# Expert layers: second matmul reads its weights in place at a register address, instead of from a copied tile

## Chip, cores and metric

One core of a Trainium2 chip runs the whole program. The metric is device time in microseconds of one execution.

## Reference

The model has six stages on 2048 tokens of 128 features: an expert layer, a state-space layer with an MLP, the same expert layer again, a soft expert layer, two delta-attention layers, and the soft expert layer again. The change touches the first and third stage, which are the same function:

```python
def _L0_ffn_ref(x, gate_w, gate_b, w1, b1, w2, b2):       # 8 experts, top 2, D = 128, H = 512
    gates = xf @ gate_w.T + gate_b
    weights, indices = jax.lax.top_k(gates, TOP_K)
    weights = jax.nn.softmax(weights, axis=-1)
    for e in range(NUM_EXPERTS):
        w_e = jnp.sum(weights * (indices == e), axis=-1, keepdims=True)
        h = jax.nn.gelu(xf @ w1[e] + b1[e], approximate=False)
        out = out + w_e * (h @ w2[e] + b2[e])
...
x = x + 0.5 * _L0_ffn_ref(_layernorm(x), ...)
```

## The kernel before

An expert stage first computes the gates, picks two experts per token, and sorts the 4096 (token, expert) pairs by expert on the chip. Each expert's pairs are padded to whole tiles of 128 rows, at most `NT` = 39 tiles per stage; `expert_of[j]` in SBUF holds the expert of tile j as an integer. Since the expert of a tile is known only at run time, something must be addressed through a register.

All weights of the eight experts lie in SBUF in `experts`, one row of `WROW` = 1156 f32 columns per partition and expert: w1 (512), w2 (512), b1 (4), b2 (128). The tile loop then runs over j = 0..38, spread over five engines. Each engine has its own program order, and semaphores join them:

- GpSimd (POOL) issues two indirect DMAs per tile: `gather(j + 4)` (L477) fetches 128 token rows from `expert_rows` into `xg`, and `scatter(j)` (L481) writes the tile's result to `expert_outs`. `gather` waits for the transpose that frees its buffer, `scatter(j)` for the result of tile j. Order on POOL: gather(j+4), scatter(j), gather(j+5), ...
- VectorE (DVE), per j: `fetch(j + 2)` waits for tile j-1 to be finished (`y_done`, `y_ready`), loads the expert number into a register (`value_load`), and copies that expert's whole row into one of three buffers `wcur` (L396); `tile_in(j + 2)` (L402) copies the transposed tokens out of PSUM; `tile_out(j)` (L408) adds b2 to the result.
- TensorE (PE), per j: `turn_tile(j + 2)` (L544), `g1(j + 1)` (L552, four matmuls with w1 from `wcur`), `g2(j)` (L561, four accumulating matmuls with w2 from `wcur`). In the profile each f32 matmul of these is two weight loads and two matmuls, so g1 and g2 show as x8 each. g1 waits for `w_ready` (the copy) and `xt_tile`, g2 for `hf_ready` of ScalarE and for `y_ready` of tile j-2.
- ScalarE (ACT): four Gelus per tile (L462), with b1 from `wcur`.

`moe_dve`, `moe_act`, `moe_pool`, `moe_pe` and `moe_sp` below are these five programs. SyncE loads the weights into `experts` ahead of the loop.

Of the kernel before, what the change touches and what calls it, by code (L numbers as in the profile page):

```python
# [7 lines left out]
P = 128  # L8
# [3 lines left out]
CH = JT * P  # L12
E = 8
# [8 lines left out]
HK = 4  # L22
NT = 2 * T + E - 1
NTP = 40
WROW = 2 * CH + HK + P

F32 = mybir.dt.float32
F32R = mybir.dt.float32r
I32 = mybir.dt.int32
# [8 lines left out]
def program(nc, A, out):  # L38
    with ExitStack() as ctx:
# [7 lines left out]
        bank = [ctx.enter_context(nc.psum_tensor(f"bank{i}", [P, CH], F32)) for i in range(8)]  # L47
# [81 lines left out]
        def flat_units(at, n):  # L129
            return flat_arena[:, at:at + n]  # L130

        experts = flat_units(0, E * WROW).rearrange("p (e r) -> p e r", e=E)
        wcur = flat_units(19 * CH, 3 * WROW).rearrange("p (q r) -> p q r", q=3)
        hf = flat_units(26 * CH, 2 * CH).rearrange("p (q n) -> p q n", q=2)
        xg, xgT, yo = (flat_units((28 + z) * CH, CH).rearrange("p (q d) -> p q d", d=P) for z in range(3))
        xT_gate = arena[:, 31:35, :]
# [11 lines left out]
        rows_i, expert_of = (tiny[:, 168 + 40 * z:208 + 40 * z] for z in range(2))  # L148
# [154 lines left out]
        def moe_dve(S, k):  # L303
# [83 lines left out]
            def fetch(j):  # L387
                if j == 0:
                    nc.vector.wait_ge(*S("w_loaded", 16 * 3 * E))
                    nc.vector.wait_ge(*S("w_bias", 1))  # L390
                    nc.vector.wait_ge(*S("expert_ready", 1))
                if j >= 3:
                    nc.vector.wait_ge(*S("y_done", j - 2))
                    nc.vector.wait_ge(*S("y_ready", j - 2))
                e = nc.vector.value_load(expert_of[0:1, j:j + 1].bitcast(I32), min_val=0, max_val=E - 1)
                nc.vector.tensor_copy(wcur[:, j % 3, :], experts[:, bass.ds(e, 1), :].squeeze(1)).then_inc(S["w_ready"], 1)  # L396

            def tile_in(j):
                nc.vector.wait_ge(*S("x_turned", j + 1))
# [4 lines left out]
            def tile_out(j):  # L404
                nc.vector.wait_ge(*S("y_done", j + 1))
                if j >= 4:
                    nc.vector.wait_ge(*S(f"put{j % 4}", 16 * (j // 4)))
                nc.vector.tensor_tensor(yo[:, j % 4, :], bank[2 + j % 2][:, 0:P], wcur[:, j % 3, 2 * CH + HK:],  # L408
                                        ALU.add).then_inc(S["y_ready"], 1)

            for j in range(2):
# [29 lines left out]
        def moe_act(S, k):  # L441
            if k == 0:
                nc.scalar.wait_ge(bias_step, 1)
                nc.scalar.activation(gw[:], bank[7][:, 0:E], ACT.Copy).then_inc(bias_step, 1)
            for c in range(C):
                nc.scalar.wait_ge(*S("xt_turned", c + 1))
                nc.scalar.activation(xT_gate[:, c, :], bank[c][:], ACT.Copy).then_inc(S["xt_ready"], 1)
            if k == 0:
                biases_act()
                nc.scalar.wait_ge(bias_step, 4)  # L450
            else:
                nc.scalar.wait_ge(*S("xt_ready", C))
            nc.scalar.activation(experts[:, :, 2 * CH:2 * CH + HK], b1T.rearrange("p (e m) -> p e m", e=E),
                                 ACT.Copy).then_inc(S["w_bias"], 1)
            nc.scalar.wait_ge(*S("logits_ready", 1))
            nc.scalar.activation(row(5), row(4), ACT.Exp).then_inc(S["exp_ready"], 1)
            for j in range(NT):
                if j >= 2:
                    nc.scalar.wait_ge(*S("y_done", j - 1))
                nc.scalar.wait_ge(*S("h_done", j + 1))  # L460
                for m in range(HK):
                    nc.scalar.activation(hf[:, j % 2, m * P:(m + 1) * P], bank[j % 2][:, m * P:(m + 1) * P], ACT.Gelu,  # L462
                                         bias=wcur[:, j % 3, 2 * CH + m:2 * CH + m + 1]).then_inc(S["hf_ready"], 1)
                if k == 0 and j == 12:
                    slots_act()

# [31 lines left out]
        def moe_pe(S, k):  # L498
            if k == 0:
                nc.tensor.wait_ge(s_gate, 32)  # L500
                nc.tensor.transpose(bank[7][:, 0:E], gwraw[:], ident[0:E, 0:E]).then_inc(bias_step, 1)

            def turn(c):
                for j in range(JT):
                    t = JT * c + j
                    nc.tensor.wait_ge(*S("xh_ready", t + 1))
                    ins = nc.tensor.transpose(bank[c][:, j * P:(j + 1) * P], XH[:, t, :], ident[:])
                ins.then_inc(S["xt_turned"], 1)

            def gates(c):  # L510
                nc.tensor.wait_ge(*S("xt_ready", c + 1))
                for j in range(JT):
                    t = JT * c + j
                    ins = nc.tensor.matmul(bank[4][:, t * E:(t + 1) * E], xT_gate[:, c, j * P:(j + 1) * P], gw[:],
                                           start=True, stop=True)
                return ins

            turn(0)
            nc.tensor.wait_ge(bias_step, 2)
            for c in range(1, C):  # L520
                turn(c)
                gates(c - 1)
            gates(C - 1).then_inc(S["gates_done"], 1)
            if k == 0:
                biases_pe()
            nc.tensor.wait_ge(s_route, 8)
            nc.tensor.wait_ge(*S("picked", 1))
            nc.tensor.matmul(bank[6][:, 0:P], lower[:], chosen, start=True, stop=True)
            nc.tensor.matmul(bank[6][:, P:2 * P], ones[:].to_broadcast([P, P]), chosen, start=True,
                             stop=True).then_inc(S["ranked"], 1)  # L530
            for h in range(2):
                nc.tensor.wait_ge(*S("hot_ready", h + 2))
                if h == 0 and k == 0:
                    nc.tensor.wait_ge(bias_step, 4)
                for n in range(h * T, h * T + T):
                    ins = nc.tensor.matmul(bank[7][:, 0:2 * NTP], hot_s[:, n, :],
                                           hot_j[:, n].rearrange("p z j -> p (z j)"), start=(n == 0), stop=(n == 2 * T - 1))
            ins.then_inc(S["hot_done"], 1)

            def turn_tile(j):  # L540
                nc.tensor.wait_ge(*S(f"got{j % 4}", 16 * (j // 4 + 1)))
                if j >= 2:
                    nc.tensor.wait_ge(*S("xt_tile", j - 1))
                nc.tensor.transpose(bank[4 + j % 2][:, 0:P], xg[:, j % 4, :], ident[:]).then_inc(S["x_turned"], 1)  # L544

            def g1(j):
                nc.tensor.wait_ge(*S("w_ready", j + 1))
                nc.tensor.wait_ge(*S("xt_tile", j + 1))
                if j >= 2:
                    nc.tensor.wait_ge(*S("hf_ready", HK * (j - 1)))  # L550
                for m in range(HK):
                    ins = nc.tensor.matmul(bank[j % 2][:, m * P:(m + 1) * P], wcur[:, j % 3, m * P:(m + 1) * P],  # L552
                                           xgT[:, j % 2, :], start=True, stop=True)
                ins.then_inc(S["h_done"], 1)

            def g2(j):
                if j >= 2:
                    nc.tensor.wait_ge(*S("y_ready", j - 1))
                for m in range(HK):
                    nc.tensor.wait_ge(*S("hf_ready", HK * j + m + 1))  # L560
                    ins = nc.tensor.matmul(bank[2 + j % 2][:, 0:P], hf[:, j % 2, m * P:(m + 1) * P],  # L561
                                           wcur[:, j % 3, CH + m * P:CH + (m + 1) * P], start=(m == 0), stop=(m == HK - 1))
                ins.then_inc(S["y_done"], 1)

            turn_tile(0)
            turn_tile(1)
            g1(0)
            for j in range(NT):
                if j + 2 < NT:
                    turn_tile(j + 2)  # L570
                if j + 1 < NT:
                    g1(j + 1)
                g2(j)
                if k == 0 and j == 11:
                    slots_pe()

        def moe_sp(S, k):
            w1, w2 = A["L0_ffn_w1"], A["L0_ffn_w2"].rearrange("e (m h) d -> e h m d", h=P)

            def load(e):  # L580
                nc.sync.dma_start(experts[:, e, 0:CH], w1[e]).then_inc(S["w_loaded"], 16)
                nc.sync.dma_start(experts[:, e, CH:2 * CH].rearrange("p (m d) -> p m d", d=P), w2[e]
                                  ).then_inc(S["w_loaded"], 16)
                nc.sync.dma_start(experts[:, e, 2 * CH + HK:], A["L0_ffn_b2"][e:e + 1, :].to_broadcast([P, P])
                                  ).then_inc(S["w_loaded"], 16)

            for c in range(C):
# [1197 lines left out]
```

## Time and profile before

| | |
|---|---|
| median of 3 runs | 902.04 us (901.8 to 903.1) |
| the profiled execution | 902.63 us |
| its span in the trace | 900.9 us |
| mean granted TensorE clock, as a share of full | 0.852 |
| first gather of the first expert loop, start of its last scatter | 40.24 us, 153.61 us |
| first gather of the second expert loop, start of its last scatter | 293.52 us, 405.63 us |
| DVE copies of weights (L396) | 78, 61.4 us |

The two expert loops take about 114 and 113 us of the 901. The other stages have no expert tiles, and do not use `experts` or `wcur`. Busy time of POOL counts the two DMA instructions, but not the fixed time between two of them, which shows as idle time put down to "issue".

### The profile page before, as it was taken

What the parts mean: (1) busy time and instruction counts of PE and PEld (TensorE: products, weight loads), DVE (VectorE), ACT (ScalarE), POOL (GpSimd) and SP (SyncE); (2) the same over time, 40 slices, a digit from 0 to 9 for tenths busy, and PEclk for the clock granted to TensorE, in tenths of its full rate; (3) what the DMA queues carried; (4) which work ended last, traced back from release to release, by engine and by line L of the source; (5) the groups of instructions that cost most, each with busy time, mean ns of one, the idle gap of its engine ahead of it and who ended that gap; (6) DMA issues with size and microseconds to landing.
All of it is one profiled execution on the core that took longest, in us unless ns stands there. A gap on an engine that the chain in (4) does not pass through costs nothing.

```text
span 900.9 us, 11056 instructions
## 1 busy us (share of the span) xinstructions
PE 619.1 (69%) x3404; PEld 492.3 (55%) x3404; DVE 558.6 (62%) x1435; ACT 348.5 (39%) x957; POOL 365.3 (41%) x442
## 2 busy tenths in 40 slices
PE   4187776068792677770499996257777768389997
PEld 4176775045572666670377884134444444267787
DVE  5655443848877444446699134988877783499612
ACT  1044443043531344441365523255444534156640
POOL 3167776441560677764500003544444431350000
PEclk9999999559685899995699996658888778679999
DMA  7821111200034111114102000000000000100301
GB/s 206 251 71 48 48 47 45 91 1 0 27 122 156 39 49 46 51 43 146 47 1 75 20 1 0 0 1 0 0 1 1 0 0 1 47 1 1 94 1 47
DMA packets 41104, 41.12 MB, mean 46 GB/s; under 512 B 5108, under 2 KB 30230, under 8 KB 41046
## 3 DMA queue, kind: packets, MB, share of 16 engines
q1 hardware_dynamic: 36054, 30.19, 10.8%
q0 software_dynamic: 4992, 10.23, 3.6%
q8 instruction: 28, 0.46, 0.2%
q14 instruction: 30, 0.25, 0.1%
HBM read 30.05 MB, written 10.35 MB: 45 GB/s over the span
## 4 chain that ended last, share of the span: by engine, by line
PE 33%; DVE 29%; POOL 18%; issue 8%; DMA 6%; ACT 5%; DVEq 0%; SPq 0%; ACTq 0%; POOLq 0%
POOL arena L477 7%; POOL expert_outs L481 7%; DMA arena<-expert_rows,arena 4%; DVE nmax L955 4%; PE bank L1154 3%; PE bank L1125 3%; PE bank L1140 3%; PE bank L494 2%; PE bank L1598 2%; PE bank L1105 2%; DVE XH L282 2%; PE bank L1599 2%; PE bank L1583 2%; PE bank L496 2%; PE bank L495 2%
## 5 line engine op out<-in xcount | busy, mean ns | idle before, releaser
L462 ACT ACTIVATE arena<-bank,arena 128x128 f32<-128x128 f32 x312 | 89.2, 368 | 162.3 <-PE bank L552 162.3
L477 POOL DMA_INDIRECT arena<-expert_rows,arena x78 | 85.3, 1094 | 75.5 <-DVE arena L384 52.4
L396 DVE COPY arena<-arena 128x1156 f32 x78 | 61.4, 787 | 63.4 <-DVE arena L408 52.8
L481 POOL DMA_INDIRECT expert_outs<-arena x78 | 84.2, 1080 | 34.7 <-issue 21.3
L552 PE MATMUL bank<-arena 128*128 128x128 f32 x624 | 86.7, 284 | 1.4 <-DVE arena L396 0.9
L561 PE MATMUL bank<-arena 128*128 128x128 f32 x624 | 82.1, 275 | 0.0
L552 PEld LDWEIGHTS bank<-arena 128*128 128x128 f32 x624 | 78.9, 198 | 2.3 <-DVE arena L396 2.3
L561 PEld LDWEIGHTS bank<-arena 128*128 128x128 f32 x624 | 76.0, 192 | 0.0
L256 POOL TENSOR_SCALAR rs<-mv 128x4 f32<-128x4 f32 x28 | 6.6, 237 | 166.9 <-DVE mv L240 166.9
L544 PE MATMUL bank<-ident,arena 128*128 128x128 f32 x78 | 26.1, 335 | 56.7 <-DMA arena<-expert_rows,arena 55.1
L1019 ACT ACTIVATE arena<-bank,nmax 128x512 f32<-128x512 f32 x64 | 43.5, 690 | 31.5 <-DVE nmax L955 31.5
L408 DVE TENSOR_TENSOR arena<-bank,arena 128x128 f32<-128x128 f32 x78 | 22.6, 290 | 50.2 <-PE bank L561 49.9
L1606 PE MATMUL bank<-wd,arena 128*128 128x128 f32 (+1 forms) x192 | 37.2, 380 | 22.9 <-DVE arena L1356 22.9
L1606 PEld LDWEIGHTS bank<-wd,arena 128*128 128x128 f32 (+1 forms) x192 | 35.4, 288 | 29.7 <-DVE arena L1356 29.7
L1425 ACT ACTIVATE arena<-bank,vcols 128x512 f32<-128x512 f32 x24 | 16.5, 686 | 85.6 <-PE bank L1574 85.6
L544 PEld LDWEIGHTS bank<-ident,arena 128*128 128x128 f32 x78 | 11.2, 143 | 70.0 <-DMA arena<-expert_rows,arena 69.8
L955 DVE TENSOR_REDUCE nmax<-bank 128x1 f32<-128x512 f32 x64 | 43.4, 691 | 7.1 <-PE bank L496 6.9
L1501 POOL TENSOR_SCALAR ssq<-ssq 128x4 f32<-128x4 f32 x20 | 4.1, 206 | 98.1 <-ACT WE L1420 98.0
L990 DVE TENSOR_SCALAR arena<-bank,vcols 128x256 f32<-128x256 f32 x16 | 7.7, 484 | 52.8 <-PE bank L1140 52.8
L1583 PE MATMUL bank<-qkvb,arena 128*128 128x392 f32 x64 | 31.8, 632 | 11.8 <-ACT th L1437 9.4
L1105 PE MATMUL bank<-ident,arena 128*128 128x128 f32 x256 | 36.4, 281 | 2.2 <-DVE hl L980 1.8
L1041 ACT ACTIVATE arena<-bank,vcols 128x256 f32<-128x256 f32 x64 | 26.6, 477 | 21.0 <-PE bank L1125 20.9
(289 smaller groups left out, 1579.7 us busy)
## 6 DMA issues: line engine op xcount, KB each, us to landing
arena<-in_L_ffn_w_dram SPq DMA_DIRECT2D x56, 256.0 KB, 4.5
expert_rows<-XH SPq DMA_DIRECT2D x16, 256.0 KB, 5.2
arena<-expert_outs SPq DMA_DIRECT2D x8, 512.0 KB, 6.5
arena<-expert_rows,arena POOLq DMA_INDIRECT x78, 2.7
expert_outs<-arena POOLq DMA_INDIRECT x78, 2.3
X<-in_L_attn_x_dram SPq DMA_DIRECT2D x4, 256.0 KB, 3.3
arena<-in_L_ffn_b_dram SPq DMA_DIRECT2D x16, 64.0 KB, 5.1
wraw<-in_L_ffn_w_dram SPq DMA_DIRECT2D x4, 256.0 KB, 7.3
```

What stands on the lines that cost most here:

```text
L396: nc.vector.tensor_copy(wcur[:, j % 3, :], experts[:, bass.ds(e, 1), :].squeeze(1)).then_inc(S["w_ready"], 1)
L462: nc.scalar.activation(hf[:, j % 2, m * P:(m + 1) * P], bank[j % 2][:, m * P:(m + 1) * P], ACT.Gelu, bias=wcur[:, j % 3, 2 * CH + m:2 * CH ...
L477: nc.gpsimd.indirect_dma_start(xg[:, j % 4, :], None, xrows[k], rows_of(j, rows_in)).then_inc(S[f"got{j % 4}"], 16)
L481: nc.gpsimd.indirect_dma_start(yrows[k], rows_of(j, rows_i), yo[:, j % 4, :], None).then_inc(S[f"put{j % 4}"], 16)
L544: nc.tensor.transpose(bank[4 + j % 2][:, 0:P], xg[:, j % 4, :], ident[:]).then_inc(S["x_turned"], 1)
L552: ins = nc.tensor.matmul(bank[j % 2][:, m * P:(m + 1) * P], wcur[:, j % 3, m * P:(m + 1) * P], xgT[:, j % 2, :], start=True, stop=True)
L561: ins = nc.tensor.matmul(bank[2 + j % 2][:, 0:P], hf[:, j % 2, m * P:(m + 1) * P], wcur[:, j % 3, CH + m * P:CH + (m + 1) * P], start=(m = ...
L955: nc.vector.tensor_reduce(nmax[:, b, k:k + 1], bank[k % 4][:], AX_X, ALU.max, negate=True).then_inc(S["nm_ready"], 1)
L1019: nc.scalar.activation(dst, bank[k % 4][:], ACT.Exp, bias=nmax[:, b, k:k + 1], accum_out=sums[:, b, k:k + 1]).then_inc(S["exp_done"], 1)
L1105: ins = nc.tensor.transpose(turn_bank(b, j)[:, k * P:(k + 1) * P], src[:, 4 * (b % 2) + k, (j % 4) * P:(j % 4 + 1) * P], ident[:])
L1583: nc.tensor.matmul(bank[4 + t % 2][:, 0:3 * P + H], hT[:, t * P:(t + 1) * P], qkvb[:, n // JT, :], start=True, stop=True).then_inc(D5["qkv ...
L1606: ins = nc.tensor.matmul(bank[2][:, t * P:(t + 1) * P], gact[0:w, m, t * P:(t + 1) * P], wd[0:w, n // JT, m, :], start=(m == 0), stop=(m = ...
```

## The change

The copy takes only 644 of the 1156 columns: w1, b1 and b2. The rows of `experts` are laid out anew so that these are adjacent (w1, b1, b2, then w2), and `wcur` shrinks to 644 columns per buffer. `g2` no longer reads w2 from `wcur`: TensorE loads the expert number of the tile into a register of its own, once per tile, and its four matmuls take their moving operand straight from `experts` at that register's address. Before the loop TensorE waits for the weights and for `expert_of`.

```diff
+WCUR = CH + HK + P
@@
-        wcur = flat_units(19 * CH, 3 * WROW).rearrange("p (q r) -> p q r", q=3)
+        wcur = flat_units(19 * CH, 3 * WCUR).rearrange("p (q r) -> p q r", q=3)
@@ fetch(j), VectorE
-                nc.vector.tensor_copy(wcur[:, j % 3, :], experts[:, bass.ds(e, 1), :].squeeze(1)).then_inc(S["w_ready"], 1)
+                nc.vector.tensor_copy(wcur[:, j % 3, :], experts[:, bass.ds(e, 1), 0:WCUR].squeeze(1)).then_inc(S["w_ready"], 1)
@@ g2(j), TensorE
                 if j >= 2:
                     nc.tensor.wait_ge(*S("y_ready", j - 1))
+                e = nc.tensor.value_load(expert_of[0:1, j:j + 1].bitcast(I32), min_val=0, max_val=E - 1)
                 for m in range(HK):
                     nc.tensor.wait_ge(*S("hf_ready", HK * j + m + 1))
                     ins = nc.tensor.matmul(bank[2 + j % 2][:, 0:P], hf[:, j % 2, m * P:(m + 1) * P],
-                                           wcur[:, j % 3, CH + m * P:CH + (m + 1) * P], start=(m == 0), stop=(m == HK - 1))
+                                           experts[:, bass.ds(e, 1), WCUR + m * P:WCUR + (m + 1) * P].squeeze(1),
+                                           start=(m == 0), stop=(m == HK - 1))
                 ins.then_inc(S["y_done"], 1)
 
+            nc.tensor.wait_ge(*S("w_loaded", 16 * 3 * E))
+            nc.tensor.wait_ge(*S("expert_ready", 1))
             turn_tile(0)
             turn_tile(1)
```

The offsets of b1 and b2 change with the layout, in the loads of SyncE, in ScalarE's bias and in `tile_out`; the number and sizes of these instructions stay as they are.

## Rows read from the trace of the kernel before

**Rows 1.** The page's costliest groups: line, engine, shapes, count, busy, mean ns, idle before

```profile
L477 POOL DMA_INDIRECT arena<-expert_rows,arena x78 | 85.3, 1094 | 75.5 <-DVE arena L384 52.4
L396 DVE COPY arena<-arena 128x1156 f32 x78 | 61.4, 787 | 63.4 <-DVE arena L408 52.8
L481 POOL DMA_INDIRECT expert_outs<-arena x78 | 84.2, 1080 | 34.7 <-issue 21.3
```

**Rows 2.** One line's instructions (L477, L481, L396): duration in ns, min/median/max

```profile
L477 POOL DMA_INDIRECT arena<-expert_rows,arena x78: 941/974/1561, 40.2 to 396.6; - x78
...
L481 POOL DMA_INDIRECT expert_outs<-arena x78: 968/990/1570, 50.5 to 405.6; - x78
...
L396 DVEq FUSED_REGOPS  x78: 57/57/65, 40.2 to 400.3; - x78
L396 DVE COPY arena<-arena x78: 753/764/1011, 40.3 to 400.4; 128x1156 f32 x78
```

**Rows 3.** Timeline of one tile: start, us, engine, line, count, idle before

```profile
102.45 0.29 DVE L408 TENSOR_TENSOR arena<-bank,arena 128x128 f32<-128x128 f32 x1 [0.74 <-PE bank L561]
...
103.14 0.33 PE L544 MATMUL bank<-ident,arena 128*128 128x128 f32 x1 [0.74 <-DMA arena<-expert_rows,arena]
103.21 0.97 PEld L552 LDWEIGHTS bank<-arena 128*128 128x128 f32 x8
103.23 1.22 POOL L477 DMA_INDIRECT arena<-expert_rows,arena  x1 [0.30 <-issue]
...
103.56 0.76 DVE L396 COPY arena<-arena 128x1156 f32 x1 [0.83 <-DVE arena L408]
104.10 0.97 PEld L561 LDWEIGHTS bank<-arena 128*128 128x128 f32 x8
...
104.75 0.99 POOL L481 DMA_INDIRECT expert_outs<-arena  x1 [0.30 <-issue]
...
106.05 1.26 POOL L477 DMA_INDIRECT arena<-expert_rows,arena  x1 [0.30 <-issue]
```

**Rows 4.** Timeline of POOL: first and last of the 139 loop rows, and one late start

```profile
50.49 1.43 POOL L481 DMA_INDIRECT expert_outs<-arena  x1 [3.39 <-DVE arena L408]
...
110.18 1.40 POOL L481 DMA_INDIRECT expert_outs<-arena  x1 [0.30 <-issue]
...
397.92 0.99 POOL L481 DMA_INDIRECT expert_outs<-arena  x1 [0.31 <-issue]
```

**Rows 5.** Timeline of DVE: the copy that meets POOL's instruction of 110.18

```profile
109.95 0.76 DVE L396 COPY arena<-arena 128x1156 f32 x1 [0.83 <-DVE arena L408]
```

**Rows 6.** DVE groups by shape: two sizes of one kind of SBUF-to-SBUF instruction

```profile
L963 DVE TENSOR_SCALAR arena<-arena,sums 128x512 f32<-128x512 f32 x32 | 13.4, 483 | 0.3
...
L289 DVE TENSOR_SCALAR XH<-U,rs 128x128 f32<-128x128 f32 x16 | 3.5, 281 | 0.1
```

**Rows 7.** Timeline of DVE, first tiles: the copies of tiles 1 and 2

```profile
45.29 0.77 DVE L396 COPY arena<-arena 128x1156 f32 x1 [0.45 <-issue]
45.97 0.28 DVE L402 COPY arena<-bank 128x128 f32<-128x128 f32 x1
46.21 0.76 DVE L396 COPY arena<-arena 128x1156 f32 x1
```

**Rows 8.** Timeline of PE while it never waits: one whole tile

```profile
302.25 0.27 PE L544 MATMUL bank<-ident,arena 128*128 128x128 f32 x1
302.36 1.06 PE L552 MATMUL bank<-arena 128*128 128x128 f32 x8
303.25 1.06 PE L561 MATMUL bank<-arena 128*128 128x128 f32 x8
304.14 0.27 PE L544 MATMUL bank<-ident,arena 128*128 128x128 f32 x1
```

**Rows 9.** Timeline, end of the first loop: PE waits for the copy, then works on

```profile
149.68 0.97 PEld L552 LDWEIGHTS bank<-arena 128*128 128x128 f32 x8 [0.24 <-DVE arena L396]
...
150.56 1.87 PEld L561 LDWEIGHTS bank<-arena 128*128 128x128 f32 x16
```

**Rows 10.** Stretches of 10 us: busy time per engine (x instructions), clock, DMA, GB/s

```profile
110.00:120.00 10.00, 7.68 (x63) 6.92 (x62) 5.13 (x12) 4.57 (x16) 7.69 (x8) 1.00 0.14 46
...
330.00:340.00 10.00, 7.74 (x64) 6.98 (x62) 4.83 (x12) 4.57 (x16) 7.87 (x8) 1.00 0.15 47
```

More of the change, by code:

```diff
@@ L407, in tile_out @@
                     nc.vector.wait_ge(*S(f"put{j % 4}", 16 * (j // 4)))
-                nc.vector.tensor_tensor(yo[:, j % 4, :], bank[2 + j % 2][:, 0:P], wcur[:, j % 3, 2 * CH + HK:],
+                nc.vector.tensor_tensor(yo[:, j % 4, :], bank[2 + j % 2][:, 0:P], wcur[:, j % 3, CH + HK:],
                                         ALU.add).then_inc(S["y_ready"], 1)
@@ L452, in moe_act @@
                 nc.scalar.wait_ge(*S("xt_ready", C))
-            nc.scalar.activation(experts[:, :, 2 * CH:2 * CH + HK], b1T.rearrange("p (e m) -> p e m", e=E),
+            nc.scalar.activation(experts[:, :, CH:CH + HK], b1T.rearrange("p (e m) -> p e m", e=E),
                                  ACT.Copy).then_inc(S["w_bias"], 1)
@@ L462, in moe_act @@
                     nc.scalar.activation(hf[:, j % 2, m * P:(m + 1) * P], bank[j % 2][:, m * P:(m + 1) * P], ACT.Gelu,
-                                         bias=wcur[:, j % 3, 2 * CH + m:2 * CH + m + 1]).then_inc(S["hf_ready"], 1)
+                                         bias=wcur[:, j % 3, CH + m:CH + m + 1]).then_inc(S["hf_ready"], 1)
                 if k == 0 and j == 12:
@@ L581, in load @@
                 nc.sync.dma_start(experts[:, e, 0:CH], w1[e]).then_inc(S["w_loaded"], 16)
-                nc.sync.dma_start(experts[:, e, CH:2 * CH].rearrange("p (m d) -> p m d", d=P), w2[e]
+                nc.sync.dma_start(experts[:, e, WCUR:WROW].rearrange("p (m d) -> p m d", d=P), w2[e]
                                   ).then_inc(S["w_loaded"], 16)
-                nc.sync.dma_start(experts[:, e, 2 * CH + HK:], A["L0_ffn_b2"][e:e + 1, :].to_broadcast([P, P])
+                nc.sync.dma_start(experts[:, e, CH + HK:WCUR], A["L0_ffn_b2"][e:e + 1, :].to_broadcast([P, P])
                                   ).then_inc(S["w_loaded"], 16)
```

## The prediction

> **What bounds the kernel now.** I read the costliest groups first, then the ten-microsecond stretches of the two expert loops, then the timeline of single tiles. By busy share TensorE leads the loops: 7.7 of 10 us, with VectorE at 5 [rows 10]. But TensorE waits in each tile, and what it waits for is the token rows' DMA (0.74 us idle before the transpose) [rows 3]. That DMA is issued by POOL, and POOL has no wait: it is busy 7.7 to 7.9 us of 10 with 8 instructions, and before each stands the same 0.30 us put down to issue [rows 3, 10]. 8 × 0.30 = 2.4 us and 7.7 us fill the stretch. So POOL's two indirect DMAs set the pace, and everything else follows them. A tile costs 106.05 − 103.23 = 2.82 us there [rows 3].
>
> How short could it be? The medians of the two are 0.97 and 0.99 us [rows 2], so 0.97 + 0.99 + 2 × 0.30 = 2.56 us per tile. The means are longer, 1.094 and 1.080 [rows 1]: 0.12 + 0.09 = 0.21 us a tile, × 78 tiles = 16.4 us. The late ones show why. The gather of 103.23 takes 1.22 us, and a weight copy ran from 103.56 to 104.32: the gather ends 0.13 us behind the copy [rows 3]. The scatter of 110.18 takes 1.40 us; the copy ran 109.95 to 110.71, and the scatter ends 0.87 us behind it, so it got no further than its first 0.1 us before the copy was over [rows 4, 5]. POOL is held by the running copy in two places: near its start and near its end. Instructions that no copy touches there keep their 0.97 or 0.99. I read the 139 of them that start from 50.49 to 397.92 us inside the loops [rows 4]: those over their usual length are over by 15.9 us in sum, and each is met by a copy. This is the quantity the change can act on, since the copy is what it shortens.
>
> **The shorter copy.** 1156 columns take 0.76 us [rows 2]. Two sizes of another SBUF-to-SBUF instruction give the slope: (483 − 281) / (512 − 128) = 0.53 ns a column [rows 6]. 512 columns fewer: 0.76 − 0.27 = 0.50 us. Bounds: in proportion, 0.76 × 644 / 1156 = 0.43; on a line from the 512-column row of 0.48 to the copy, 0.54. I take 0.50, nearest to an SBUF copy's own slope. VectorE's own saving, 78 × 0.27 = 21 us of busy time, buys nothing directly: VectorE waits in every tile (0.74 us before `tile_out`) [rows 3].
>
> **What POOL gets back.** A copy that ends 0.27 us earlier takes up to 0.27 us off the hold. If the copies kept their places relative to POOL, I subtract 0.26 from each of the 139 excesses and stop at zero: 3.4 of 15.9 us remain, a gain of 12.5. If the places were at random, chance of meeting and length of hold both scale with the copy: (0.50 / 0.76)² = 0.43 remains, a gain of 16.4 × 0.57 = 9.3 us. They are not fixed, since a faster POOL moves TensorE, which moves the copy. I take 10. Bounds: 16.4 us if no hold is left; near 0 if the new rhythm puts each copy's end where it hurts.
>
> **The register load on TensorE.** No TensorE load stands in the trace; VectorE's is the nearest. From the end of `tile_out` to the copy are 0.83 us [rows 3], which hold the answer to its own semaphore, the load and one register operation of 0.057 us [rows 2]. Does an engine work on meanwhile? On VectorE it does: the copy of 46.21 starts while the `tile_in` of 45.97 still runs, with no idle, so its load ran under the work ahead of it [rows 7]. On TensorE the load of g2(j) stands behind g1(j+1), whose matmuls take 0.89 us until g2 [rows 8], and behind a transpose that waits 0.74 us for DMA [rows 3]. The expert number is long there. If TensorE hands its instructions on before it runs them, the load lies under g1 fully or nearly; I take 0.15 us exposed a tile, bounds 0 and 0.83. The four matmuls' addresses may cost a register operation each, or one for each of the eight instructions: 0.23 to 0.46 us, in a stretch of 0.97 us of weight loads [rows 3], so under them.
>
> Is there room? Without any wait TensorE does a whole tile in 304.14 − 302.25 = 1.89 us [rows 8]. With 0.15 it is 2.04, against POOL's new 2.56 to 2.7. The result comes later by the same 0.15, and for it too there is room: the scatter of 104.75 can have used at the latest the result that `tile_out` finished at 102.45 + 0.29 = 102.74, 2.0 us earlier [rows 3]. So in the middle of the loops this costs nothing. Without cover it would cost its full length on the tiles where POOL waits: filling the pipeline, and the last three, whose weight loads follow each other closely [rows 9]. About five tiles a loop × 2 × 0.15 = 1.5 us. Against that, TensorE waited 0.24 us for a copy at the end of the first loop [rows 9]; that goes, and a like piece at the start: −0.5 in all. Queued behind the load are g2 and then the next transpose, and POOL's gather waits for a transpose four tiles before it, which has run long ago.
>
> A rule of the Trainium skill bears on this (Advanced Engine Details and Errata, Sequencer Loop): engine instructions go into a queue and wait there, and while the sequencer carries out a control instruction further ones can be queued. By it the engine goes on with what it was handed, as VectorE's rows show [rows 7], and exposure would be 0 in place of 0.15: 1.5 us less. A rule that speaks against the change is in TensorE: Matmul & The Clock Gate, step 2, Decode and dispatch: decoded in the sequencer's own code a matmul costs some 62 ns. No run here shows whether a register address forces that; by it g2's eight would issue in 0.5 us, less than they take to run, and the sum would not move.
>
> **The rest at nothing.** The two new waits of TensorE lie before the first transpose. The copy of tile 0 waits for the same two things and for more, and g1(0) waits for that copy, so they come from under work that is there; the copy of tile 1 already runs at 45.29 [rows 7]. Loads, biases and `tile_out` keep count and size; the stages after the loops don't touch these tiles.
>
> **Sum.** −10 + 1.5 − 0.5 = −9.0 us on the profiled 902.6, 893.6; the median shown is 0.6 lower: 893.0.
>
> **Rivals.** A measurement here tells 0.2% (1.8 us) from no change.
>
> (a) Forecast, POOL stays the bound and loses most of its holds: 888 to 898, 0.58.
>
> (b) The holds vanish nearly all, nothing exposed: 902 − 16.4 = 886, 0.09. For it: 81 of the 139 have no hold over 0.03 us already.
>
> (c) Rhythm eats the gain: the shorter copy still ends in POOL's held places, as the copies follow POOL by way of gathers and transposes. Gain 0 to 4 us: 898 to 902, 0.14. Against it: the holds now are spread from 0.1 to 0.6 us, no one lock.
>
> (d) The other side, slower: TensorE becomes the bound. It decides from the point where its tile exceeds 2.8 us, that is where load and address operations add over 0.91 to its 1.89 [rows 8]. If the load starts only after g1 has run, and its addresses are not hidden: 1.89 + 0.83 + 3 × 0.057 = 2.89, (2.89 − 2.80) × 78 = +7: 909. With an operation for each of eight instructions, 1.89 + 0.83 + 7 × 0.057 = 3.12: +25, 927. For it: in each tile the load stands between two bursts that are back to back now [rows 8]. Against it: VectorE's load under running work [rows 7]. 0.19.
>
> **Numbers.** Likeliest 893. From (b)'s 886 through (a) and (c) to the lower end of (d): 886 to 907 leaves out most of (d), about 0.17. The likeliest alone: 888 to 898. Faster by over 0.2% is (a), (b) and half of (c): 0.74. Same: the rest of (c), with a sliver of (d): 0.08. Slower: 0.18.
>
> **What would show it.** The copy at 0.50 us; POOL's two means near 1.03 and 1.02 with medians unchanged and still 0.30 us issue before each; the distance of gathers near 2.68. TensorE's L561 should follow g1 with a gap up to 0.2 us, and its idle time before the transpose should shrink but stay. Wrong: a gap near 0.8 us before each L561, the idle before the transpose gone, and POOL idle for L544 or L408.

## Result and profile after

The changed kernel took 890.76 us (890.64 to 894.08, 4 runs) against 902.57 us (901.8 to 904.5, 4 runs) of the kernel before: ratio 0.988, 95% interval 0.9852 to 0.9907. A second series gave 893.07 us and 0.9902 (0.9883 to 0.9922). The forecast was 893.0, faster.

First the page's groups of the changed kernel (line numbers are one or two higher than before), which answer to [rows 1]:

```profile
L478 POOL DMA_INDIRECT arena<-expert_rows,arena x78 | 76.5, 980 | 74.6 <-DVE arena L385 51.5
L482 POOL DMA_INDIRECT expert_outs<-arena x78 | 80.2, 1028 | 38.9 <-issue 20.9
...
L397 DVE COPY arena<-arena 128x644 f32 x78 | 42.8, 548 | 64.6 <-DVE arena L409 53.7
```

POOL's two means fell from 1094 and 1080 ns to 980 and 1028, close to the 0.97 and 0.99 us of an instruction that nothing holds. The copies take 18.6 us less in all. The durations by line (ns, min/median/max), which answer to [rows 2]:

```profile
L478 POOL DMA_INDIRECT arena<-expert_rows,arena x78: 944/968/1240, 40.3 to 387.4; - x78
...
L482 POOL DMA_INDIRECT expert_outs<-arena x78: 963/987/1312, 51.7 to 395.8; - x78
...
L397 DVE COPY arena<-arena x78: 495/497/749, 40.3 to 390.7; 128x644 f32 x78
```

The medians are those of before, the longest instructions shrank from 1.56 and 1.57 us to 1.24 and 1.31. Next one tile of the timeline, which answers to [rows 3]:

```profile
97.50 0.29 DVE L409 TENSOR_TENSOR arena<-bank,arena 128x128 f32<-128x128 f32 x1 [0.20 <-PE bank L563]
97.87 0.97 POOL L478 DMA_INDIRECT arena<-expert_rows,arena  x1 [0.30 <-issue]
...
98.25 0.33 PE L545 MATMUL bank<-ident,arena 128*128 128x128 f32 x1 [0.79 <-DMA arena<-expert_rows,arena]
98.33 0.97 PEld L553 LDWEIGHTS bank<-arena 128*128 128x128 f32 x8
...
98.70 0.49 DVE L397 COPY arena<-arena 128x644 f32 x1 [0.91 <-DVE arena L409]
...
99.14 0.99 POOL L482 DMA_INDIRECT expert_outs<-arena  x1 [0.30 <-issue]
99.21 0.97 PEld L563 LDWEIGHTS bank<-arena 128*128 128x128 f32 x8
...
100.43 0.97 POOL L478 DMA_INDIRECT arena<-expert_rows,arena  x1 [0.30 <-issue]
```

The tile costs 100.43 − 97.87 = 2.56 us in place of 2.82. In this tile POOL still waits for nothing but the 0.30 of issue, and TensorE still waits for the gather (0.79 us). The second matmul's weight loads begin 99.21 − 98.33 = 0.88 us behind the first's, as before. Where did the register load go? The engine's sequencer, the part that reads its instructions and hands them on, has rows of its own (PEldq). These are the rows of that tile, asked by the line of the load (duration in ns, then start in us):

```profile
L560 PEldq TENSOR_LOAD <-arena x1: 297/297/297, 98.4 to 98.4; - x1
L560 PEldq FUSED_REGOPS  x1: 151/151/151, 98.7 to 98.7; - x1
L560 PEldq SEQ_ASSERT  x1: 18/18/18, 98.9 to 98.9; - x1
...
L563 PEldq FUSED_REGOPS  x4: 46/46/60, 99.0 to 99.4; - x4
```

The load starts at 98.4, right behind the transpose, and the first of the four address operations starts at 99.0, before the second matmul's turn at 99.21. It lies wholly under the first matmul, with 0.1 to 0.2 us to spare.

The balance of the profiled executions. I call the time that a POOL DMA instruction runs over its usual length a hold. The holds, in sum over the two loops, fell from 15.9 to 3.7 us: −12.2. From first gather to last scatter the loops went from 113.4 and 112.1 us to 108.1 and 108.7: −8.7 together. So 3.5 us came back inside. It stands in POOL's waits for a result of VectorE ahead of a scatter, which rose from 13.4 to 18.0 us over both loops. 2.1 us lie in the filling of the pipeline (the first scatter starts 11.5 and 10.3 us after the first gather, before 10.3 and 9.5), and most of the rest in one place of the second loop:

```profile
337.30 0.33 PE L545 MATMUL bank<-ident,arena 128*128 128x128 f32 x1 [2.10 <-DMA arena<-expert_rows,arena]
...
338.92 1.83 PEld L563 LDWEIGHTS bank<-arena 128*128 128x128 f32 x8
...
341.65 0.98 POOL L482 DMA_INDIRECT expert_outs<-arena  x1 [2.11 <-DVE arena L409]
```

One gather lands late, TensorE stands still for 2.1 us, its granted clock then goes to the lower level, 1.2 GHz (eight weight loads in 1.83 us in place of 0.97), the result is late, and POOL waits 2.11 us for it. Neither place belongs to the change for certain: in the second profile of the same kernel the first scatters start 10.7 and 9.1 us after the first gathers, the loops take 212.8 us together, 12.7 less than before, and the holds are 13.6 less. The span of the first profile is 11.8 us shorter, its loops 8.7. The other 3.1 lie in stages where nothing changed; executions of the kernel before differ by more than that (898 to 905 us over all series), so I give them no cause.

### The profile page after: what moved, and what is told of

It reads as the page before. It is cut to its first block, busy times and chain, and to the rows that moved or that the text cites. A ratio compares the mean times of both kernels' runs of the same rounds, so it can differ in the third digit from the quotient of the medians.

```text
span 889.1 us, 11530 instructions
## 1 busy us (share of the span) xinstructions
PE 617.4 (69%) x3404; PEld 491.5 (55%) x3404; DVE 542.9 (61%) x1435; ACT 347.9 (39%) x957; POOL 352.7 (40%) x442
## 4 chain that ended last, share of the span: by engine, by line
PE 33%; DVE 31%; POOL 16%; issue 8%; DMA 6%; ACT 6%; DVEq 0%; SPq 0%; ACTq 0%; POOLq 0%
POOL expert_outs L482 6%; POOL arena L478 5%; DVE nmax L960 4%; DMA arena<-expert_rows,arena 4%; PE bank L1159 3%; PE bank L1130 3%; PE bank L1145 3%; PE bank L1603 2%; PE bank L1110 2%; DVE XH L283 2%; PE bank L1604 2%; PE bank L553 2%; PE bank L1588 2%; PE bank L495 2%; PE bank L1611 2%
## 5 line engine op out<-in xcount | busy, mean ns | idle before, releaser
L478 POOL DMA_INDIRECT arena<-expert_rows,arena x78 | 76.5, 980 | 74.6 <-DVE arena L385 51.5
L482 POOL DMA_INDIRECT expert_outs<-arena x78 | 80.2, 1028 | 38.9 <-issue 20.9
L553 PE MATMUL bank<-arena 128*128 128x128 f32 x624 | 87.8, 286 | 1.7 <-issue 0.9
L563 PE MATMUL bank<-arena 128*128 x624 | 85.7, 282 | 0.0
L397 DVE COPY arena<-arena 128x644 f32 x78 | 42.8, 548 | 64.6 <-DVE arena L409 53.7
L553 PEld LDWEIGHTS bank<-arena 128*128 128x128 f32 x624 | 79.7, 200 | 3.0 <-DVE arena L397 2.9
L563 PEld LDWEIGHTS bank<-arena 128*128 128x128 f32 x624 | 78.3, 197 | 0.3
L545 PE MATMUL bank<-ident,arena 128*128 128x128 f32 x78 | 25.7, 330 | 44.2 <-DMA arena<-expert_rows,arena 41.3
L1611 PE MATMUL bank<-wd,arena 128*128 128x128 f32 (+1 forms) x192 | 35.6, 368 | 22.9 <-DVE arena L1361 22.9
L1588 PE MATMUL bank<-qkvb,arena 128*128 128x392 f32 x64 | 30.1, 601 | 13.3 <-ACT th L1442 10.7
L1046 ACT ACTIVATE arena<-bank,vcols 128x256 f32<-128x256 f32 x64 | 26.6, 476 | 21.0 <-PE bank L1130 20.9
```

The source lines that it names most:

```text
L478: nc.gpsimd.indirect_dma_start(xg[:, j % 4, :], None, xrows[k], rows_of(j, rows_in)).then_inc(S[f"got{j % 4}"], 16)
L482: nc.gpsimd.indirect_dma_start(yrows[k], rows_of(j, rows_i), yo[:, j % 4, :], None).then_inc(S[f"put{j % 4}"], 16)
L1588: nc.tensor.matmul(bank[4 + t % 2][:, 0:3 * P + H], hT[:, t * P:(t + 1) * P], qkvb[:, n // JT, :], start=True, stop=True).then_inc(D5["qkv ...
L1611: ins = nc.tensor.matmul(bank[2][:, t * P:(t + 1) * P], gact[0:w, m, t * P:(t + 1) * P], wd[0:w, n // JT, m, :], start=(m == 0), stop=(m = ...
```

## Experiments

The versions ran in four series, on four chips, each series beside the kernel before. "Holds" is the sum as above, from the one profiled execution. Two versions are incomplete, as the table says, and serve only to read times.

| kernel | median us | ratio to before (95%) | holds us |
|---|---|---|---|
| before, first comparison | 902.57 | | 15.9 |
| changed kernel again | 893.07 | 0.9902 (0.9883 to 0.9922) | 2.3 |
| copy of all 1156 columns | 904.89 | 1.0024 (1.0009 to 1.0040) | 16.1 |
| w2 at a fixed address (leaves out the expert choice of w2) | 889.83 | 0.9862 (0.9844 to 0.9880) | 3.6 |
| copy of 132 columns (leaves out the expert choice of w1) | 890.16 | 0.9847 (0.9815 to 0.9879) | 0.1 |
| copy on ScalarE | 890.56 | 0.9870 (0.9841 to 0.9900) | 0.1 |
| before, copy cut in two | 896.78 | 0.9939 (0.9912 to 0.9967) | 7.7 |
| before, one unused load | 907.34 | 1.0057 (1.0032 to 1.0083) | 13.5 |
| the same, again | 905.48 | 1.0032 (1.0009 to 1.0055) | 14.9 |
| before, two unused loads | 907.04 | 1.0056 (1.0037 to 1.0076) | 15.5 |
| before, five more waits | 901.77 | 0.9998 (0.9977 to 1.0019) | 15.3 |
| load ahead of the transpose | 890.35 | 0.9875 (0.9840 to 0.9909) | 2.9 |
| changed, copy cut in two | 893.32 | 0.9906 (0.9881 to 0.9932) | 1.3 |

**The changed kernel again.** No edit.

> The changed kernel once more, as the level against which the other runs of this series are read: 890.8 us, POOL's holds (its two DMA instructions beyond their usual 0.97 and 0.99 us) near 3.7 us in sum over the two loops, against 15.9 before.

It came out 2 us above the first median, with overlapping intervals. All differences of 2 us below are at the edge of what these series tell, and a comparison within one series is worth more than one across two.

**Is it the copy?**

```diff
-        wcur = flat_units(19 * CH, 3 * WCUR).rearrange("p (q r) -> p q r", q=3)
+        wcur = flat_units(19 * CH, 3 * WROW).rearrange("p (q r) -> p q r", q=3)
-                nc.vector.tensor_copy(wcur[:, j % 3, :], experts[:, bass.ds(e, 1), 0:WCUR].squeeze(1)).then_inc(S["w_ready"], 1)
+                nc.vector.tensor_copy(wcur[:, j % 3, :], experts[:, bass.ds(e, 1), :].squeeze(1)).then_inc(S["w_ready"], 1)
```

> The changed kernel, but VectorE copies all 1156 columns again; TensorE still reads w2 in place at its register. Theory A (the gain is POOL's shorter holds under a shorter copy, and nothing else): everything is given back, 901 to 905 us, copy 0.76 us, holds 14 to 17 us in sum. Rival B (reading w2 in place helps by itself, for example because the second matmul no longer depends on the copied tile): at most half is given back, 890 to 896.

Everything is given back and a little more (+0.24%). Reading w2 in place gains nothing of itself: rival B falls. This is also the cleanest pair of the document, since the two kernels ran in one series and differ in the width of the copy alone: 904.89 against 893.07 us is 11.8 us, and their holds differ by 16.1 − 2.3 = 13.8 us. The next version shortens the copy further:

```diff
 g1: -  wcur[:, j % 3, m * P:(m + 1) * P]          + experts[:, 0, WCUR + m * P:WCUR + (m + 1) * P]
-WCUR = CH + HK + P
+WCUR = HK + P                                      # rows laid out as b1, b2, w1, w2
```

> The changed kernel with a copy of only b1 and b2, 132 columns; the first matmul reads expert 0's w1 at a fixed address, so the expert choice of w1 is left out. Theory A: copy 0.23 us, holds under 1 us in sum, each loop 2 us shorter than the changed kernel's, 886 to 888. Rival D (the remaining loss is not from the copy but from waits for TensorE and for late gathers): 890 to 891, holds gone and no time gained.

```profile
L397 DVE COPY arena<-arena x78: 229/230/476, 40.4 to 388.0; 128x132 f32 x78
```

The copy took the 0.23 us expected (median; the mean is 0.275, as some copies are lengthened), and the holds were gone. The median time, 890.2, is above the 886 to 888 expected, though the ratio is the lowest of all, and 2.9 us below the changed kernel of its series. The sum of both loops is 212.5 us; the changed kernel's was 216.8 in one profile and 212.8 in the other. POOL's waits for a result are 17.9 us, against 13.4 in the kernel before and 18.0 and 16.3 in the changed one: once most of the holds are gone, these waits are what is left, and the last few holds give little. Rival D has that part. The next version keeps the 644 columns and changes the engine that copies them:

```diff
-                nc.vector.tensor_copy(wcur[:, j % 3, :], experts[:, bass.ds(e, 1), 0:WCUR].squeeze(1)).then_inc(S["w_ready"], 1)
+                nc.scalar.activation(wcur[:, j % 3, :], experts[:, bass.ds(e, 1), 0:WCUR].squeeze(1), ACT.Copy).then_inc(S["w_ready"], 1)
```

> The changed kernel with the 644-column copy moved from VectorE to ScalarE, behind the four Gelus of the tile before; same bytes, register load on ScalarE. Theory A (a hold comes from VectorE's copy and not from the bytes that are copied): POOL's holds vanish, its two means fall to 0.97 and 0.99 us, 886 to 890 us. Rival E (any engine's copy in SBUF at that moment holds POOL, or ScalarE, with Gelus of 1.14 us and a copy of some 0.8 us a tile, becomes the bound): holds stay, or a pace above 2.7 us a tile, 892 or more.

Page groups of that kernel:

```profile
L485 POOL DMA_INDIRECT expert_outs<-arena x78 | 76.9, 986 | 41.4 <-DVE arena L398 20.9 <-issue 20.5
L481 POOL DMA_INDIRECT arena<-expert_rows,arena x78 | 75.8, 971 | 75.5 <-DVE arena L385 52.4 <-issue 22.5 <-PE bank L548 0.6
L454 ACT ACTIVATE arena<-arena 128x644 f32 x78 | 57.6, 741 | 76.4 <-DVE arena L398 39.3 <-DVE arena L372 30.6 <-issue 5.7
```

The same bytes, copied by ScalarE in 0.74 us a tile, which is longer than VectorE's 0.50, hold POOL not at all: means of 971 and 986 ns. The hold belongs to VectorE's copy. The time is that of the changed kernel; POOL's waits for a result are 20.9 us there.

**Does POOL get its turn between two copies?** The kernel before, with

```diff
-                nc.vector.tensor_copy(wcur[:, j % 3, :], experts[:, bass.ds(e, 1), :].squeeze(1)).then_inc(S["w_ready"], 1)
+                nc.vector.tensor_copy(wcur[:, j % 3, 0:578], experts[:, bass.ds(e, 1), 0:578].squeeze(1))
+                nc.vector.tensor_copy(wcur[:, j % 3, 578:], experts[:, bass.ds(e, 1), 578:].squeeze(1)).then_inc(S["w_ready"], 1)
```

> The kernel before, with each 1156-column copy cut into two of 578 columns, one right behind the other. Theory A in its strict form (POOL gets its turn only when a copying instruction ends, and does get it between two): holds fall toward those of a 0.46 us copy, 3 to 6 us in sum instead of 16, though VectorE is busier; 892 to 897 us. Rival F (VectorE's second piece starts at once and POOL waits for both, so that the length of the whole stretch counts): holds 16 to 20 us, 902 to 907.

```profile
87.92 0.97 POOL L478 DMA_INDIRECT arena<-expert_rows,arena  x1 [0.30 <-issue]
88.17 0.46 DVE L396 COPY arena<-arena 128x578 f32 x1 [0.84 <-DVE arena L409]
88.55 0.60 DVE L397 COPY arena<-arena 128x578 f32 x1
```

Five microseconds faster though VectorE copies the same 1156 columns and is busy for longer. The holds halve, 15.9 to 7.7, not quite to the 3 to 6 I expected. In the rows above the second copy takes 0.60 in place of 0.46 us, and POOL's gather keeps its 0.97: as I read it, POOL got its turn between the two. By the same edit on the changed kernel nothing is to be had:

```diff
+                nc.vector.tensor_copy(wcur[:, j % 3, 0:322], experts[:, bass.ds(e, 1), 0:322].squeeze(1))
+                nc.vector.tensor_copy(wcur[:, j % 3, 322:], experts[:, bass.ds(e, 1), 322:WCUR].squeeze(1)).then_inc(S["w_ready"], 1)
```

> The changed kernel with its 644-column copy cut into two of 322, back to back. Theory A with the turn between two pieces, as the split of the copy before showed: holds under 2 us in sum, 888.5 to 891, little below the changed kernel since only 2 to 4 us of holds were left. Rival F: as the changed kernel or up to 2 us slower, by VectorE's longer stretch.

893.3, above the 888.5 to 891 expected: the holds are nearly gone, 1.3 us, and the time is not lower. POOL's waits for a result are 21.5 us.

**What does the register load cost?**

```diff
-                e = nc.tensor.value_load(expert_of[0:1, j:j + 1].bitcast(I32), min_val=0, max_val=E - 1)
-                                           experts[:, bass.ds(e, 1), WCUR + m * P:WCUR + (m + 1) * P].squeeze(1),
+                                           experts[:, 0, WCUR + m * P:WCUR + (m + 1) * P],
```

> The changed kernel without TensorE's register: the second matmul always reads expert 0's w2, so the expert choice of w2 is left out. Theory A (the register load lies under the first matmul and costs nothing): within 1.5 us of the changed kernel, 889.5 to 892, and the distance from the first matmul's weight loads to the second's stays 0.89 us in both. Rival C (the load is exposed while the pipeline fills and in the last tiles, where the changed kernel's first scatter came 1.2 and 0.8 us later after the first gather than before): 887 to 889, first scatter 10.3 and 9.5 us after the first gather again.

889.8 us and 0.9862. The changed kernel of the same series has 0.9902, 3.6 us more, with intervals that just miss each other (0.9880 and 0.9883); the 0.988 of the first series is 1.6 us more, with intervals that overlap. So the load costs some 2 to 4 us here, or nothing. The two profiled executions of that series, 889.2 us without the register and 890.1 with it, are too close to show its place: the loops take 212.9 and 212.8 us together, the first scatters come 10.6 and 9.4 us after the first gathers without it and 10.7 and 9.1 with it, and POOL's waits for a result are 13.7 and 16.3 us, its holds 3.6 and 2.3. The other way round, the kernel before with an unused load (this version, the one with two loads and the one with five waits also have one more wait ahead of the first transpose):

```diff
+                nc.tensor.value_load(expert_of[0:1, j:j + 1].bitcast(I32), min_val=0, max_val=E - 1)
                 for m in range(HK):
                     nc.tensor.wait_ge(*S("hf_ready", HK * j + m + 1))
```

> The kernel before, with only TensorE's register load added ahead of each second matmul and its value not used. Theory A (the load is hidden): no change beyond 1.5 us, 901 to 904, and 0.89 us from the first matmul's weight loads to the second's. Rival C (the load is exposed where TensorE is behind): 904 to 908.

> The version with one unused register load per tile once more, beside the one with padding: again 905 to 908 if its 0.6% is a property of the program, 901 to 904 if it was chance.

Slower by 0.57% and 0.32%, both clear of zero: theory A as I had put it (within 1.5 us) is wrong here. Yet the distance between the two matmuls' weight loads has the same median, 0.89 us. So it is not plain exposure, by which I mean time that the load adds between the two. With two loads there is exposure:

> The kernel before with two unused register loads on TensorE ahead of each second matmul instead of one. The load's issue took 0.70 us under the first matmul's 0.89. Theory A with this margin: a second one stands out by 0.4 to 0.6 us, the distance between the two matmuls' weight loads becomes 1.3 to 1.5 us, TensorE's tile 2.3 to 2.5 us, still under POOL's 2.8: time 905 to 910, hardly above one load's. Rival H (each load costs its length on the critical path): 905 plus 5 or more again, 911 to 935.

```profile
97.94 0.97 PEld L552 LDWEIGHTS bank<-arena 128*128 128x128 f32 x8
...
99.31 0.97 PEld L563 LDWEIGHTS bank<-arena 128*128 128x128 f32 x8 [0.41 <-issue]
```

99.31 − 97.94 = 1.37 us, median 1.36 over the tiles: 0.47 us exposed in each. And the time is 907.0, as with one load. A further half microsecond a tile on TensorE's path costs nothing that can be told, as expected where POOL sets the pace; what costs comes with the first load. Is it the longer program?

```diff
+                nc.tensor.wait_ge(*S("expert_ready", 1))      # five times
```

> The kernel before with five more waits on TensorE ahead of each second matmul, all on a semaphore that is long at its value, and no register load. Rival G (what costs in the version with an unused load is that TensorE's program has more instructions, fetched at other moments, which makes gathers land late and the clock fall): 905 to 908, and more than one gap of over 1.9 us in TensorE's matmuls. Rival J (it is the load itself, its read of SBUF or its hold of the sequencer): 901 to 903.5.

No change, 0.9998, so rival G falls in its simple form. What the profiles of the unused load show is this (POOL, then weight loads of TensorE, from its first run):

```profile
319.84 1.21 POOL L477 DMA_INDIRECT arena<-expert_rows,arena  x1 [0.30 <-issue]
...
323.72 0.14 PEld L544 LDWEIGHTS bank<-ident,arena 128*128 128x128 f32 x1 [2.19 <-DMA arena<-expert_rows,arena]
...
324.68 1.65 PEld L562 LDWEIGHTS bank<-arena 128*128 128x128 f32 x8
```

A gather issued at 319.84 lands 3.8 us later (median 2.6), TensorE idles 2.2 us and drops to the lower clock. A transfer of instructions (the DMA kind "instruction" of the profile) lies in that stretch, at 321.4 us. In the loops of this profile there are nine gaps, places where over 1.9 us pass from one matmul's start to the next one's. Each lies within 0.5 us of such a fetch, and four are followed by a stretch at the lower clock; the second profile has nine gaps and two such stretches. The kernel before has one gap and none, with as many fetches in its loops (21, against 20 and 22). POOL's waits for results are 22.9 and 22.5 us in place of 13.4. With the five waits, five gaps, no stretch, and 13.1.

The gaps do not settle it, though. With two loads, just as slow, there are only two gaps and two stretches. And the full copy above has the same register load, three gaps and no stretch, and lost 2 us rather than 3 to 5. What the three slow profiles share is that POOL waits longer for results: 20.0 us with two loads. Why a load makes results late is not shown, and stays open.

**The load elsewhere.** `value_load` moved ahead of `turn_tile(j + 2)`:

> The changed kernel with TensorE's register load moved ahead of the transpose's wait for the gather, where the sequencer stands idle, instead of behind the first matmul's issue. Theory A (under the first matmul the load is fully hidden): same as the changed kernel, 890 to 893. Rival C (its 3 us against the version without a register come from where it stands in the order): 887 to 889.5. Rival G (the 3 us come from late gathers and lower clock, which the number of instructions shifts about): no better than the changed kernel, with the two or three gaps of over 1.9 us in TensorE's matmuls still beside an instruction fetch.

0.9875: between the changed kernel and the fixed address, and not to be told from either. None of the complete versions beats the changed kernel clearly.

## Why the prediction was right, point by point

**POOL is the bound.** Right: in the middle of the changed kernel's loops POOL still works with hardly a wait, and a tile costs 2.56 us where nothing holds it.

**The copy takes 0.50 us.** Right, 0.497 median. The slope of the other SBUF instruction held. VectorE saved 18.6 us of copying and not 21, since more copies are lengthened by POOL's instructions.

**POOL gets back 10 us, by two reckonings 9.3 and 12.5.** Right in mechanism, a little small: 12.2 in the first profile, near the reckoning with the copies in their old places, and 13.6 in the second, beyond both. Full copy, ScalarE's copy, the 132 columns and the cut copy each moved the holds as this says. The forecast of the two means, 1.03 and 1.02 us, missed the first, 0.98. That the gathers would be 2.68 us apart was near: 33 steps from 53.04 to 140.01 us give 2.64, before 2.81.

**The load is hidden, 0.15 us exposed, 1.5 us in all.** Hidden: yes, the median exposure is 0, and the mean distance between the two matmuls' weight loads is 0.99 and 0.98 us against 0.96 before, so 0.02 to 0.03 us a tile where I had 0.15. Its price is another matter. In the kernel before an unused load costs 3 to 5 us without exposure, in the changed one perhaps 2 to 4; the sum had no term for that, and its cause is not shown. Nor had the sum a term for POOL's waits for results, which rose by 3 to 5 us. Both worked against a gain in holds that was larger than 10. That the forecast lies 2 us from the first median and on the second is in part this luck.

**Room on TensorE.** Right, and now measured: 0.47 us more a tile changed nothing between one load and two. The point from which rival (d) would decide, 0.91 us, was not reached. The idle time before the transpose shrank but stayed, as forecast: 55.1 us over the run before, 41.3 now.

**Rivals.** Of them (b) came nearest in POOL's holds: 12.2 of 16 went. But the narrow copy took all holds away and still did not reach 886, so its step from holds to time fails at the end. (c) did not happen: of the 78 copies 49 began within the first 0.55 us of a POOL instruction before, where they can hold it, and 25 and 19 in the two profiles of the changed kernel. (d) did not: the load ran beside the matmuls at work.

The Trainium skill (Advanced Engine Details and Errata, Sequencer Loop) has the rule that further engine instructions can be read and queued while the sequencer carries out a control instruction. The trace agrees: load and address operations ran from 98.4 to 99.4 us while matmuls went on. The decode cost that the Trainium skill names (TensorE: Matmul & The Clock Gate, step 2, Decode and dispatch) did not show: eight weight loads in 0.97 us with the register as without. That does not rule it out, since by the prediction's own estimate it would fit under the matmuls.

The holds match the Trainium skill (SBUF — State Buffer, section "SBUF: two separate sides") in that GpSimd is locked out of a shared pair of ports while VectorE copies f32 within SBUF, and that ScalarE has ports of its own: 15.9 us of holds under VectorE's copy, 0.1 under ScalarE's. Its clause that the one who starts first keeps the ports for its whole instruction is not what the rows show: the copy of 103.56 starts 0.33 us into a gather, keeps its 0.76 us, and the gather is the one that ends late [rows 3].

## What to carry to other kernels

When one engine has no wait at all and sets the pace, compare its instructions' means with their medians: the difference here, 0.21 us of 2.8, was all that the change could act on, and three quarters of it came back. The instruction of another engine that overlapped the long ones named the culprit. VectorE's SBUF copies then cost twice. In the kernel before, cutting the copy in two gained 0.6% and shortening it 1.0 to 1.2%; once it was short, cutting it or moving it to ScalarE took nearly all remaining holds and gained nothing more. A register load fits under matmuls that run longer than it, but count more than its exposure: here it cost 0.3 to 0.6% when nothing was gained by it.

## What the hardware showed unexpectedly

- TensorE's register load takes 0.30 us plus 0.15 and 0.02 of register work, some 0.6 us from its start to the first address operation with the gaps; VectorE's takes 0.30 us too. The four dependent addresses take some 0.05 us each.
- One unused load per tile made the kernel 3 to 5 us slower with nothing exposed; a second, exposed by 0.47 us a tile, added nothing.
- An instruction fetch beside a gather went with a landing of 3.8 in place of 2.6 us in the case shown. Behind an idle time of some 2 us TensorE's granted clock fell to the lower level for some microseconds in several places, and in others it did not: four of nine gaps in the first profile of the unused load, one of three in that of the changed kernel.
- POOL's DMA instruction also makes the copy wait, for a short piece only: copies that start 0.55 to 0.75 us into it take up to 0.25 us longer and leave it alone. That is where 24 and 33 of the 78 copies of the changed kernel fell in its two profiles, 11 in the kernel before.
